# Weight loads of nine phases issued and awaited inside the block of the norm, shift or routing before them

## The chip, the core and the metric

The kernel is one program on one core of a Trainium2 chip. The core has five engines that run their own instruction streams: TensorE (PE), VectorE (DVE), ScalarE (ACT), GpSimd (POOL) and SyncE (SP), which here only issues DMAs and waits. The metric is the device time of one execution in microseconds, lower is better; the figure quoted is the median of several executions.

## The reference

Four transformer layers over 4096 tokens of width 128 (float32). `x` stays as [128, 4096], features on partitions, in on-chip memory. Cut to what matters:

```python
def _layernorm(x):                       # mean and variance over the 128 features
    return (x - m) / jnp.sqrt(v + 1e-5)

xn = _layernorm(x); x = x + L0_attn(xn) + L0_ffn(xn)   # attention across the 16 heads of a token;
                                                       # a 2-layer local-attention transformer as "ffn"
xn = _layernorm(x); x = x + L1_attn(xn) + L1_ffn(xn)   # causal attention; 8 experts, top 2
xn = _layernorm(x); x = x + L2_attn(xn) + L2_ffn(xn)   # retention with decay; 8 experts, top 2
xn = _layernorm(x); x = x + L3_attn(xn) + L3_ffn(xn)   # latent attention across heads; switch ffn

def shift_token(t):                      # in L0_ffn, ahead of each attention and each feed-forward
    t1, t2 = jnp.split(t, 2, axis=-1)    # features 64..127 come from the token before
    t2 = jnp.pad(t2, ((0, 0), (1, 0), (0, 0)))[:, :-1]
    return jnp.concatenate([t1, t2], axis=-1)

# L0_ffn, one of its 2 layers
h = shift_token(x); x = x + window_attention(h)
h = shift_token(x); h = layernorm(h) * lg + lb
a, g = jnp.split(h @ w1 + b1, 2); x = x + (a * gelu(g)) @ w2 + b2
```

The switch feed-forward first routes: logits, softmax, the best expert of each token, a running count against the capacity, and the gate as a row over the tokens.

## The kernel before

`build_program` (L2541) runs eight phases one after the other. Each phase is a function that takes tensors in on-chip memory, semaphores and one or more blocks (`with nc.Block()`). A block gives each engine a piece of code; at its end all five engines meet in a barrier, and no engine starts the next block before all have finished this one. A `Scope` (L34) frees what a phase took: where it had semaphores, they are cleared and there is one more barrier (L46). No scheduler moves anything: the order on each engine is the order written in its piece of the block.

Phases have weights of their own, fetched by `load_phase` (L59) with one DMA each on SyncE's queue; each load adds 16 to the semaphore `landed` when it has arrived. Nine phases pass `load_phase` a function `meanwhile`, work that does not need the weights. For these `load_phase` makes one block in which SyncE issues the loads and the other four engines do nothing (L70), calls `meanwhile()`, which opens blocks of its own, and then makes a block in which SyncE waits for `landed` (L75). `meanwhile` is

- `layernorm` (L83) for the head-wise attention (6 loads), the narrow attention (7), the retention (14) and the latent attention (11). It works in eight chunks of 512 columns: TensorE centres by a matrix product, ScalarE squares, TensorE sums, ScalarE takes the root, VectorE inverts it, TensorE spreads it over the partitions, VectorE multiplies;
- `shift_tokens` (L2002) for the two window attentions (7 loads each, 2336 KB or 2.39 MB by the page's list of DMA issues): VectorE copies one half of the features, ScalarE the other half shifted by one token, GpSimd clears the first column;
- `shift_tokens` and then `layernorm` for the two gated feed-forwards `geglu` (L2407, 4 loads each);
- `route` (L981) for the switch feed-forward (L1520, 3 loads).

The window attention has a further small block behind its loads (L2070), in which VectorE multiplies a table just loaded by the gains, and then its main block (L2088), in which SyncE at first zeroes buffers in device memory. The very first load (L2556) and the two expert phases, which load inside their main block, are not of this kind. Tiles named `a_...` belong to an attention, `f0w_`, `f0g_` and `f0n_` to the window attention, the gated layer and its norm, `ln_` to a norm ahead of an attention, `f_ht` is the shifted input. Layers share names.

Of the kernel before, what the change touches and what calls it, by code (L numbers as in the profile page):

```python
# [58 lines left out]
def load_phase(s, loads, meanwhile=None):  # L59


    nc = s.nc
    landed = s.sem(f"landed{len(s.sems)}")

    def start(sp):
        for dst, src in loads:
            sp.dma_start(dst, src).then_inc(landed, 16)

    if meanwhile:
        with nc.Block() as block:  # L70
            @block.sync
            def _(sp):
                start(sp)
        meanwhile()
    with nc.Block() as block:  # L75
        @block.sync
        def _(sp):
            if not meanwhile:
                start(sp)
            sp.wait_ge(landed, 16 * len(loads))  # L80


def layernorm(nc, name, src, dst, tables, gain=None, shift=None):  # L83

    centre, average, eps_col, ident = tables
    CB = CH // P
    with ExitStack() as ctx:
        s = Scope(nc, ctx, name)
# [10 lines left out]

        with nc.Block() as block:  # L100
            @block.tensor
            def _(pe):
# [877 lines left out]

def route(nc, name, gate, tables, xn, kind, rows, rows_f=None):  # L981

# [6 lines left out]
    with ExitStack() as ctx:  # L989
# [23 lines left out]

        with nc.Block() as block:
            @block.tensor
            def _(pe):
# [503 lines left out]
def switch_ffn(nc, name, w, c, xn, res, gate, tables):  # L1520


    with ExitStack() as ctx:
# [3 lines left out]
        load_phase(s, [(we[:], w["we"]), (be[:], w["be"]), (ones3[:], c["onesb"][0:3])],  # L1527
                   lambda: route(nc, name + "r", gate, tables, xn, "switch", rows))
        y = s.sb("y", [P, 2, CH])
# [471 lines left out]

def shift_tokens(nc, name, src, dst):  # L2002

    HALF = D // 2
    with ExitStack() as ctx:
        s = Scope(nc, ctx, name)
        moved = s.sem("moved")
        seqs = lambda t, lo, hi: t[lo:hi].rearrange("p (b n) -> p b n", b=BATCH)
        with nc.Block() as block:
            @block.vector  # L2010
            def _(dve):
# [467 lines left out]
def local_transformer(nc, name, w, c, xn, res, norm_tables, ln, blank):  # L2479

    with ExitStack() as ctx:
        s = Scope(nc, ctx, name)
        xf, ht = s.sb("xf", [P, TOK]), s.sb("ht", [P, TOK])
        for l in range(DEPTH):
            wl = {k[1:]: v for k, v in w.items() if k[0] == str(l)}
            src = xf if l else xn

            def shift_and_norm():
                shift_tokens(nc, f"{name}t{l}", xf, ht)
                layernorm(nc, f"{name}n{l}", ht, ht, norm_tables, gain=ln[:, 2 * l:2 * l + 1],  # L2490
                          shift=ln[:, 2 * l + 1:2 * l + 2])

            window_attention(nc, f"{name}w{l}", wl, c, ht, src, xf, lambda: shift_tokens(nc, f"{name}s{l}", src, ht),
                             None if l else blank)
# [46 lines left out]
def build_program(nc, t, out):  # L2541

    with ExitStack() as ctx:
# [24 lines left out]
        def norm(name):  # L2568
            return lambda: layernorm(nc, name, x, xn, norm_tables)

# [93 lines left out]
```

## Time and profile before

| | |
|---|---|
| median of 3 runs | 2959.05 us (2957.01 to 2964.15) |
| the profiled execution | 2952.57 us, its span 2950.7 us |
| busy: PE, DVE, ACT, POOL | 2251.8 (76%), 1875.4 (64%), 1353.2 (46%), 1218.6 us (41%) |
| mean granted clock of TensorE | 0.885 of full speed |
| DMA, mean over the span | 33 GB/s; HBM read 52.54 MB, written 39.78 MB |

"Busy" counts the time in which an engine executes; waits at semaphores and barriers, branches and the issuing of DMAs don't count. The shares are means over phases with different limits. SPq is SyncE's queue: a row of it is the time that it takes to issue one or more DMAs, not the transfer. In the timeline, what stands in brackets is how long the engine sat idle before the row and what released it.

### The profile page before, as it was taken

The numbers are of one execution on the slowest core, as the hardware profiler recorded it, in microseconds if no ns is written. First come the engines' busy times: TensorE is split into PE (matmuls) and PEld (weight loads), VectorE is DVE, ScalarE is ACT, GpSimd is POOL, SyncE is SP. The second block draws the span as 40 slices with busy tenths as digits, with TensorE's granted clock in tenths as the row PEclk, the third lists the DMA queues.
The fourth block names the chain that finished last, engine by engine and source line by source line (L and its number), as shares of the span: only waits on it lengthen the run. The fifth ranks groups of instructions, "written<-read, shape, count | busy, mean of one in ns | idle before, by whom it ended". The sixth has DMA issues, their size and how long they took to land. (4 is left out here: it accounts for less than half of the span.)

```text
span 2950.7 us, 51713 instructions
## 1 busy us (share of the span) xinstructions
PE 2251.8 (76%) x18792; PEld 1484.5 (50%) x18792; DVE 1875.4 (64%) x3121; ACT 1353.2 (46%) x3160; POOL 1218.6 (41%) x1107
## 2 busy tenths in 40 slices
PE   5775888878788878567877888678688758767886
PEld 4664555553455553322222222568556558746764
DVE  4997777733777743478686774434366445438993
ACT  1111788843688852246565666345124247411211
POOL 3663666610566620122222211453332072428990
PEclk8998999979899989779999887789799679977997
DMA  1001100000000000302020200242200132200000
GB/s 37 1 1 62 48 2 2 1 9 32 1 2 2 2 8 0 81 12 66 23 66 23 66 23 2 94 117 68 88 2 2 53 104 86 58 26 1 1 1 30
DMA packets 92996, 95.99 MB, mean 33 GB/s; under 512 B 14380, under 2 KB 74574, under 8 KB 91726
## 3 DMA queue, kind: packets, MB, share of 16 engines
q1 hardware_dynamic: 62094, 64.81, 7.4%
q0 software_dynamic: 8192, 16.79, 2.0%
q10 hardware_dynamic: 22464, 11.14, 1.3%
q8 instruction: 150, 2.46, 0.4%
q14 instruction: 96, 0.79, 0.1%
HBM read 52.54 MB, written 39.78 MB: 31 GB/s over the span
## 5 line engine op out<-in xcount | busy, mean ns | idle before, releaser
L509 ACT ACTIVATE a_pr<-a_st 128x512 f32<-128x512 f32 (+1 forms) x512 | 267.1, 576 | 223.7 <-PE a_st L401 222.1
L632 DVE TENSOR_REDUCE a_tops<-a_ab 128x8 f32<-128x1024 f32 (+1 forms) x240 | 262.3, 1146 | 123.9 <-PE a_ab L308 120.3
L824 PE MATMUL a_ct_ps<-a_ident,a_pv 128*128 128x128 f32 x2048 | 256.3, 286 | 86.1 <-DVE a_pv L950 86.1
L824 PEld LDWEIGHTS a_ct_ps<-a_ident,a_pv 128*128 128x128 f32 x2048 | 244.5, 199 | 116.0 <-DVE a_pv L950 113.7
L2223 ACT ACTIVATE f0w_ex<-f0w_sv_ps,f0w_shift,f0w_rnorm 128x128 f32<-128x128 f32 x512 | 228.8, 468 | 71.7 <-DVE f0w_shift L2373 71.7
L308 PE MATMUL a_ab<-a_kx,a_qx 48*128 48x128 bf16 (+3 forms) x1152 | 158.0, 307 | 117.7 <-DVE a_tops L632 47.0
L1316 ACT ACTIVATE f_wc<-f_wall 128x772 f32 x170 | 143.6, 847 | 153.4 <-PE f_y_ps L1262 150.6
L401 PE MATMUL a_st<-a_qx,a_kx 51*128 51x512 bf16 (+3 forms) x768 | 200.7, 361 | 3.2 <-ACT a_pr L509 1.8
L417 PE MATMUL a_ob<-a_pr,a_vq 128*32 128x512 f32 (+3 forms) x1536 | 191.3, 573 | 10.6 <-ACT a_osum L483 10.0
L2298 POOL TENSOR_TENSOR f0w_rnorm<-f0w_clipped,f0w_minus_half 128x16 f32<-128x16 f32 x64 | 188.2, 2941 | 22.6 <-DVE f0w_clipped L2333 22.3
L1371 POOL DMA_INDIRECT f_yg<-slots_y,f_slots x128 | 121.6, 950 | 182.1 <-DMA slots_y<-f_y 133.5
L579 POOL TENSOR_SCALAR_AFFINE_SELECT a_pr<-a_pr 128x512 f32<-128x512 f32 x128 | 81.5, 637 | 275.7 <-ACT a_pr L509 205.9
L1252 PE MATMUL f_h_ps<-f_xT,f_wc 128*128 128x128 f32 x1360 | 189.1, 284 | 5.1 <-DVE f_xT L1450 5.1
L1363 POOL DMA_INDIRECT slots_x<-f_xt,f_slots x128 | 123.3, 964 | 155.4 <-DVE f_slots L1435 117.0
L2305 POOL TENSOR_TENSOR f0w_ex<-f0w_ex,f0w_inv 128x512 f32<-128x512 f32 x128 | 133.2, 1041 | 116.5 <-DVE f0w_inv L2382 116.5
L1252 PEld LDWEIGHTS f_h_ps<-f_xT,f_wc 128*128 128x128 f32 x1360 | 173.5, 200 | 7.8 <-DVE f_xT L1450 6.7
L919 POOL TENSOR_TENSOR a_prod<-a_qkv 128x2048 f32<-128x2048 f32 x32 | 144.1, 4506 | 70.6 <-ACT a_qkv L856 70.6
L927 DVE TENSOR_REDUCE a_sp_ps<-a_prod 128x256 f32<-128x2048 f32 x64 | 146.2, 2284 | 29.3 <-POOL a_prod L919 29.1
L2104 PE MATMUL f0w_qk_ps<-f0w_wqkv,f_ht 128*128 128x512 f32 x256 | 129.5, 631 | 33.5 <-PEq L2070 26.4
L868 ACT ACTIVATE a_ct<-a_ct_ps 128x128 f32<-128x128 f32 x64 | 17.8, 278 | 296.4 <-PE a_ct_ps L824 296.4
L308 PEld LDWEIGHTS a_ab<-a_kx,a_qx 48*128 48x128 bf16 x1152 | 58.7, 100 | 188.0 <-DVE a_tops L632 93.4
L950 DVE TENSOR_TENSOR a_pv<-a_sp_ps,a_qkv 128x2048 f32<-128x2048 f32 x64 | 146.6, 2291 | 2.2
(328 smaller groups left out, 5347.0 us busy)
## 6 DMA issues: line engine op xcount, KB each, us to landing
a_stacked<-a_part SPq DMA_DIRECT2D x48, 256.0 KB, 3.8
f_xin<-slots_x SPq DMA_DIRECT2D x38, 256.0 KB, 3.4
slots_y<-f_y ACTq DMA_DIRECT2D x38, 256.0 KB, 2.6
f_wall<-in_f_wall SPq DMA_DIRECT2D x2, 3088.0 KB, 10.7
a_kx<-a_stacked SPq DMA_DIRECT2D x32, 192.0 KB, 3.5
a_qx<-a_stacked SPq DMA_DIRECT2D x32, 192.0 KB, 4.6
slots_x<-f0w_zeros SPq DMA_DIRECT2D x1, 3008.0 KB, 16.1
slots_x<-f0w_zeros SPq DMA_DIRECT2D x2, 1216.0 KB, 11.9
```

The source lines that it names most:

```text
L308: return nc.tensor.matmul(out[:, at * P:(at + n) * P], q[:, g, qb * P:qb * P + P], k[:, g, kb * P:(kb + n) * P], start=True, stop=True, sk ...
L401: mm = nc.tensor.matmul(st[:, n % STB, x * (CH - at):(x + 1) * (CH - at)], kx[r:r + M_ROW + 3, u % RING, g, kb * P:kb * P + P], qx[r:r + M ...
L417: mm = nc.tensor.matmul(ob[32 * h:32 * h + 32, at:CH], vq[:, u // QUADS % 2, kb, 4 * (u % QUADS) + h], pr[:, i % PRS, h, at:CH], start=kb ...
L509: nc.scalar.activation(pr[:, i % PRS, e, at:CH], st[:, n % STB, 0:CH - at], ACT.Exp, scale=SCALE8).then_inc(exp_done, 1)
L632: nc.vector.tensor_reduce(out, ab[:, sl, :, 0:cols].rearrange("p j (a n) -> p j a n", n=P), AX.X, ALU.max).then_inc(ab_read["dve"], 1)
L824: mm = nc.tensor.matmul(ct_ps[:, 0:P], pv[:, i % 2, g].rearrange("p h d -> p (h d)"), ident[:], start=g == 0, stop=g == HEADS - 1)
L919: nc.gpsimd.tensor_tensor(prod[:, i % 3], q3, k3, ALU.mult).then_inc(prod_ready, 1)
L927: nc.vector.tensor_reduce(score, prod[:, i % 3], AX.X, ALU.add).then_inc(scored, 1)
L950: nc.vector.tensor_tensor(pv[:, i % 2], pgh, vgd, ALU.mult).then_inc(pv_ready, 1)
L1252: mm = nc.tensor.matmul(h_ps[:, t % HR, j], wc[:, t % WR, j * P:j * P + P], xT[:, b % 2, k], start=True, stop=True)
L2223: e = nc.scalar.activation(ex[:, sl, par, j], sv_ps[:, sl, par, j * P:j * P + P], ACT.Exp, scale=rnorm[:, sl, h:h + 1], bias=shift[:, sl, ...
L2298: nc.gpsimd.tensor_tensor(rnorm[:, i % 2], clipped[:, i % 2], minus_half[:], ALU.pow).then_inc(rnorm_ready, 1)
```

## The change

`load_phase` no longer makes its two blocks where there is a `meanwhile`. It hands two functions to it: `start`, which issues the loads, and `finish`, which waits for them. The new function `sync_loads` makes them SyncE's piece of a block that is there anyway: both in the norm's block for the four norms, both in the route's block, both in the shift's block for the window attentions, and `start` in the shift's and `finish` in the norm's block for the gated feed-forwards. Loads, their order on the queue, their destinations and all the work of the other engines stay as they were. 18 blocks are gone.

```diff
@@ load_phase
+    def finish(sp):
+        sp.wait_ge(landed, 16 * len(loads))
+
     if meanwhile:
+        meanwhile(start, finish)
+    else:
         with nc.Block() as block:
             @block.sync
             def _(sp):
                 start(sp)
-        meanwhile()
-    with nc.Block() as block:
+                finish(sp)
+
+def sync_loads(block, start, finish):
+    if start or finish:
         @block.sync
         def _(sp):
-            if not meanwhile:
+            if start:
                 start(sp)
-            sp.wait_ge(landed, 16 * len(loads))
+            if finish:
+                finish(sp)
@@ layernorm, and in the same way route and shift_tokens
         with nc.Block() as block:
+            sync_loads(block, start, finish)
             @block.tensor
@@ local_transformer
-            def shift_and_norm():
-                shift_tokens(nc, f"{name}t{l}", xf, ht)
+            def shift_and_norm(start, finish):
+                shift_tokens(nc, f"{name}t{l}", xf, ht, start)
                 layernorm(nc, f"{name}n{l}", ht, ht, norm_tables, gain=ln[:, 2 * l:2 * l + 1],
-                          shift=ln[:, 2 * l + 1:2 * l + 2])
+                          shift=ln[:, 2 * l + 1:2 * l + 2], finish=finish)
-            window_attention(nc, f"{name}w{l}", wl, c, ht, src, xf, lambda: shift_tokens(nc, f"{name}s{l}", src, ht),
+            window_attention(nc, f"{name}w{l}", wl, c, ht, src, xf, lambda *sync: shift_tokens(nc, f"{name}s{l}", src, ht, *sync),
@@ build_program, and in the same way switch_ffn with its route
-            return lambda: layernorm(nc, name, x, xn, norm_tables)
+            return lambda start, finish: layernorm(nc, name, x, xn, norm_tables, start=start, finish=finish)
```

On SyncE, from the last load of the first head-wise attention to the first load of the window attention behind it. A branch ends a block or enters one; `a0_landed0` is the semaphore of the loads (semaphores are reused, and the listing names each by its first use), `barrier_..._release` the end of a barrier.

```order
 L67 DMA a_ident<-in_ident 128x128
-L70 UNCONDITIONAL_BRANCH
-L76 UNCONDITIONAL_BRANCH [waits barrier_Pool_Activation_PE_DVE_SP_release]
-L75 UNCONDITIONAL_BRANCH [waits a0_landed0]
-L71 UNCONDITIONAL_BRANCH [waits barrier_Pool_Activation_PE_DVE_SP_release]
+L109 UNCONDITIONAL_BRANCH [waits a0_landed0]
+L84 UNCONDITIONAL_BRANCH [waits barrier_Pool_Activation_PE_DVE_SP_release]
 L67 DMA f0w_wqkv<-in_f_0wqkv 128x1536
```

The end of the issue block (L70) and the entry of the wait block (L76) are gone. The wait for the loads stands directly behind the last load, at the end of the norm's block (L109 in the changed kernel).

On SyncE, from the last load of the second window attention to the first load of the gated feed-forward behind it (the first window attention reads alike).

```order
 L67 DMA f0w_identb<-in_identb 128x128
-L70 UNCONDITIONAL_BRANCH
-L76 UNCONDITIONAL_BRANCH [waits barrier_Pool_Activation_PE_DVE_SP_release]
-L75 UNCONDITIONAL_BRANCH [waits a0_landed0]
-L71 UNCONDITIONAL_BRANCH [waits barrier_Pool_Activation_PE_DVE_SP_release]
+L2020 UNCONDITIONAL_BRANCH [waits a0_landed0]
+L84 UNCONDITIONAL_BRANCH [waits barrier_Pool_Activation_PE_DVE_SP_release]
 L67 DMA f0g_w<-in_f_1w 128x682
```

The wait for the loads moves from a block of its own behind the shift into the shift's block (L2020); the barrier at the release of the shift's semaphores, which no row shows, now lies behind it.

On SyncE, from the last load of the first gated feed-forward to the first load of the next window attention.

```order
 L67 DMA f0g_b<-in_f_0b 128x1
-L70 UNCONDITIONAL_BRANCH
-L76 UNCONDITIONAL_BRANCH [waits barrier_Pool_Activation_PE_DVE_SP_release]
-L75 UNCONDITIONAL_BRANCH [waits a0_landed0]
-L71 UNCONDITIONAL_BRANCH [waits barrier_Pool_Activation_PE_DVE_SP_release]
+L2020 UNCONDITIONAL_BRANCH
+L84 UNCONDITIONAL_BRANCH [waits barrier_Pool_Activation_PE_DVE_SP_release]
+L109 UNCONDITIONAL_BRANCH [waits a0_landed0]
+L84 UNCONDITIONAL_BRANCH [waits barrier_Pool_Activation_PE_DVE_SP_release]
 L67 DMA f0w_wqkv<-in_f_1wqkv 128x1536
```

Here the loads are issued in the shift's block, which ends without a wait (L2020), and the wait comes one block later, in the norm's (L109).

## Rows read from the trace of the kernel before

**Rows 1.** Waits of SyncE's queue: who for whom; us in total, times, longest.

```profile
SPq L75 <- DMA f0w_identb<-in_identb: 1.4, 2, 0.8
```

**Rows 2.** Timeline at the first norm: start us, us, engine, line, operation.

```profile
11.53 0.33 SPq L67 DMA_DIRECT2D a_wqkv<-in_a_wqkv  x1
...
14.44 0.50 PEld L107 LDWEIGHTS ln_cen_ps<-all_x,all_centre 128*128 128x128 f32 x2 [14.44 <-issue]
```

**Rows 3.** Timeline, end of the first norm and start of the head-wise attention.

```profile
37.73 0.69 DVE L171 TENSOR_TENSOR all_xn<-all_xn,ln_bc_ps 128x512 f32<-128x512 f32 x1 [0.21 <-PE ln_bc_ps L123]
39.53 0.42 POOL L886 MEMSET a_bparts<- 96x384 bf16 x1 [39.02 <-POOLq L75]
```

**Rows 4.** Timeline, first window attention: loads, shift, table block, main block.

```profile
274.66 0.33 SPq L67 DMA_DIRECT2D f0w_wqkv<-in_f_0wqkv  x1
...
278.49 3.61 ACT L2016 ACTIVATE f_ht<-all_xn 64x4092 f32<-64x4092 f32 x1 [5.57 <-PEq L70]
...
283.96 0.12 POOL L2073 MEMSET f0w_minus_half<- 128x16 f32 x1 [5.39 <-POOLq L75]
284.00 2.29 DVE L2079 TENSOR_TENSOR f0w_table<-f0w_table,f0w_gains 128x2048 f32<-128x2048 f32 x1 [3.21 <-PEq L75]
...
286.58 0.38 SPq L2094 DMA_DIRECT2D slots_x<-f0w_zeros  x1
286.59 0.50 PEld L2104 LDWEIGHTS f0w_qk_ps<-f0w_wqkv,f_ht 128*128 128x128 f32 x2 [13.32 <-issue]
```

**Rows 5.** Timeline, the two gated feed-forwards: loads, shift, norm's first row.

```profile
619.19 1.11 SPq L67 DMA_DIRECT2D f0g_w<-in_f_0w  x2
...
621.73 3.61 ACT L2016 ACTIVATE f_ht<-f_xf 64x4092 f32<-64x4092 f32 x1 [5.87 <-PEq L70]
...
626.00 1.28 ACT L139 ACT_TABLE_LOAD   x1 [0.67 <-PEq L46]
...
1071.42 0.81 SPq L67 DMA_DIRECT2D f0g_w<-in_f_1w  x2
...
1073.65 3.61 ACT L2016 ACTIVATE f_ht<-f_xf 64x4092 f32<-64x4092 f32 x1 [4.63 <-PEq L70]
```

**Rows 6.** Timeline, narrow attention, retention, latent attention, switch: first load, first work.

```profile
1181.21 0.33 SPq L67 DMA_DIRECT2D a_wqk<-in_a_wq  x1
...
1184.80 0.50 PEld L107 LDWEIGHTS ln_cen_ps<-all_x,all_centre 128*128 128x128 f32 x2 [6.84 <-issue]
...
2106.45 0.34 SPq L67 DMA_DIRECT2D a_wqk<-in_a_wqk  x1
...
2114.20 0.50 PEld L107 LDWEIGHTS ln_cen_ps<-all_x,all_centre 128*128 128x128 f32 x2 [9.72 <-issue]
...
2138.90 0.69 DVE L171 TENSOR_TENSOR all_xn<-all_xn,ln_bc_ps 128x512 f32<-128x512 f32 x1 [0.21 <-PE ln_bc_ps L123]
...
2611.76 0.35 SPq L67 DMA_DIRECT2D a_wqkv<-in_a_wqkv  x1
...
2617.00 0.50 PEld L107 LDWEIGHTS ln_cen_ps<-all_x,all_centre 128*128 128x128 f32 x2 [7.21 <-issue]
...
2892.38 0.33 SPq L67 DMA_DIRECT2D f_we<-in_f_we  x1
...
2894.03 13.00 PEld L1018 LDWEIGHTS f3r_logit_ps<-all_gates,all_xn 128*128 128x128 f32 x64 [3.06 <-issue]
```

**Rows 7.** Windows: stretch, us, busy of five engines, PE clock, DMA share, GB/s.

```profile
2120.00:2122.00 2.00, 2.00 (x12) 1.30 (x13) 0.65 (x2) 0.75 (x2) 0.00 (x0) 0.99 0.01 4
282.60:283.20 0.60, 0.00 (x0) 0.00 (x0) 0.00 (x0) 0.00 (x0) 0.00 (x0) 0.50 0.21 52
619.19:657.26 38.07, 27.48 (x144) 21.10 (x144) 14.67 (x25) 16.31 (x27) 0.10 (x1) 0.72 0.06 15
1071.42:1105.98 34.56, 24.26 (x144) 18.27 (x144) 14.67 (x25) 16.31 (x28) 0.10 (x1) 0.85 0.06 16
1210.00:1700.00 490.00, 359.97 (x2809) 120.75 (x2809) 358.65 (x375) 264.25 (x508) 124.36 (x191) 0.86 0.19 50
```

More of the change, by code:

```diff
@@ L73, in _, with layernorm @@
                 start(sp)
-        meanwhile()
-    with nc.Block() as block:
+                finish(sp)
+def sync_loads(block, start, finish):
+    if start or finish:
         @block.sync
         def _(sp):
-            if not meanwhile:
+            if start:
                 start(sp)
-            sp.wait_ge(landed, 16 * len(loads))
-def layernorm(nc, name, src, dst, tables, gain=None, shift=None):
+            if finish:
+                finish(sp)
+def layernorm(nc, name, src, dst, tables, gain=None, shift=None, start=None, finish=None):
     centre, average, eps_col, ident = tables
@@ L978, with route @@
 NBLK = TOK // P
-def route(nc, name, gate, tables, xn, kind, rows, rows_f=None):
+def route(nc, name, gate, tables, xn, kind, rows, start=None, finish=None, rows_f=None):
     CAP = TOK // EXPERTS
@@ L1014, in route @@
         with nc.Block() as block:
+            sync_loads(block, start, finish)
             @block.tensor
@@ L1527, in switch_ffn @@
         load_phase(s, [(we[:], w["we"]), (be[:], w["be"]), (ones3[:], c["onesb"][0:3])],
-                   lambda: route(nc, name + "r", gate, tables, xn, "switch", rows))
+                   lambda *sync: route(nc, name + "r", gate, tables, xn, "switch", rows, *sync))
         y = s.sb("y", [P, 2, CH])
@@ L1999, with shift_tokens @@
 FF = int(D * 4 * 2 / 3)
-def shift_tokens(nc, name, src, dst):
+def shift_tokens(nc, name, src, dst, start=None, finish=None):
     HALF = D // 2
@@ L2009, in shift_tokens @@
         with nc.Block() as block:
+            sync_loads(block, start, finish)
             @block.vector
```

## Prediction

> **What bounds the kernel now.** I first read the page. TensorE is busy for 76% of the span, VectorE for 64%, and no other engine for more than 50%, so no single engine is the bound. The program is a row of blocks, and every block ends in a barrier of all five engines; a block's length is that of its slowest engine, and the span is the sum of the blocks. There is no slack between blocks: what goes out of one moves everything behind it forward by as much. The page's chain of waits only covers the last block, so it says nothing of this; I read the waits of the DMA-issuing queue instead. Behind the first norm its only waits on weights in L75, the block that waits for them, are two on the last table of the window attention, 1.4 us together [rows 1]. So of the nine phases that load behind a norm, a shift or the routing, seven find their weights landed when they are awaited; two do not.
>
> Then I read the timeline around each of the nine places. At the first one the queue issues six loads from 11.53 on, and TensorE's first weight load of the layer norm comes at 14.44 [rows 2]: 2.91 us in which four engines sit at a barrier while SyncE issues. After the norm VectorE ends at 37.73 + 0.69 = 38.42, and the next phase begins at 39.53 [rows 3]: 1.11 us for two block ends, the clearing of the norm's semaphores and one block that holds only SyncE's wait.
>
> **The issue blocks.** After the change the loads are SyncE's part of the norm's own block. Where SyncE and TensorE begin in one block in this trace they do it together (the zeroing of the slots is issued at 286.58, TensorE starts at 286.59 [rows 4]). So the norm begins where the first load is issued now, and the gain is the distance between these two rows. The places where the work behind is a norm or the routing: 2.91 (first head-wise attention), 1184.80 - 1181.21 = 3.59 (narrow attention), 2114.20 - 2106.45 = 7.75 (retention, 14 loads), 2617.00 - 2611.76 = 5.24 (latent attention, 11 loads), 2894.03 - 2892.38 = 1.65 (switch feed-forward, three loads) [rows 2, 6]. Sum 21.14. In the two gated feed-forwards the loads move into the block of the shift: 621.73 - 619.19 = 2.54 and 1073.65 - 1071.42 = 2.23 [rows 5], and the shift on ScalarE (3.61 us) is longer than the issue of four loads (these 2.54 and 2.23 us, barrier included), so it hides all of it. Sum 4.77. Together 25.91 us. What hides the issue is the norm of some 24 us, the routing of some 30, or the shift; only in the shift is the cover of the same order as what it hides.
>
> **The wait blocks.** In those seven phases the wait moves into the norm's or the routing's block, where it is over long before VectorE is done: even retention's loads, issued from 2106.45, are off the DMA engines by 2120 (share 0.01 from 2120 to 2122 [rows 7]), 13.6 us after the first issue, while the norm takes 24. A removed wait block is worth one block end and one block start. From below: two blocks that follow each other without anything between cost 0.30 (VectorE's table product 284.00 + 2.29 = 286.29, next work 286.59 [rows 4]). From above: the shift's block and the norm's block with the release of the shift's semaphores between them cost 625.34 (621.73 + 3.61) to 626.00 = 0.66 [rows 5], against the 1.11 of [rows 3], which has the same pieces and the wait block: 0.45. The second is the same passage with and without, so I take 0.4, nearer to it. Seven times 0.4 = 2.8 (2.1 to 3.2).
>
> **The two window attentions.** Here the gain does not come. The shift would begin 278.49 - 274.66 = 3.83 us earlier, but it now ends at 282.10, and work only goes on at 283.96 [rows 4]. The passage without a wait on data would be 1.1, so at 283.2; the rest is the wait on 2.39 MB of tables, which are still moving at 282.6 to 283.2 (share 0.21 [rows 7]). Their landing, 283.96 - 0.3 = 283.66, is tied to the first issue (9.0 us after it), and the first issue does not move relative to the block before. After the change SyncE waits for it inside the shift's block, so the release of the shift's semaphores, which now runs while the tables are in flight, comes behind the landing: 0.66 in place of 0.30. Each place then loses 0.36 us instead of gaining; the second one repeats the pattern in 8.98 us where the first takes 9.30. Sum -0.7. Behind SyncE's new wait nothing is queued but its own branch into the next block, and all four others wait for that branch. The bounds: at best the landing does not bind at all, and each place takes 3.61 + 0.66 = 4.27 instead of 9.30 or 8.98, 9.7 us more gain in all; the bytes that are moving until 282.6 exclude most of it. At worst the early shift slows the landing, by no more than the 0.9 us of wait seen.
>
> The Trainium skill (DMA: Bandwidth & Descriptors, Anatomy of one DMA) says that a semaphore only rises when the last byte is confirmed written, and fits a DMA on the GpSimd path as about 2.0 us plus bytes over 436 GB/s, which for 2.39 MB is an estimate of 7.5 us; this trace, on SyncE's path and with seven loads in a row, has 9.0. By that estimate the landing would be at 282.2 and each place would take 8.1 us, a gain of about 2 us in all instead of the loss of 0.7, and the time would be 2928; the rule that the landing is what SyncE waits for agrees with the rows and speaks against a gain at these two places.
>
> **The sum.** 25.91 + 2.8 - 0.7 = 28.0 us. The profiled execution took 2952.57 us (span 2950.71 and 1.86 around it), so it would become 2924.6. The median of the runs shown is 2959.05, 6.48 above the profiled one; nothing in the change touches that difference, so I forecast 2959.05 - 28.0 = 2931.0. The runs spread over 7 us, so this median alone is uncertain by some 3 us.
>
> **Rivals.** (a) The early norm is slower. It would run from its first moment beside its own loads, and without the pause that it has before it now. For it: retention's norm, which starts while the DMA engines are full, takes 2114.20 to 2138.90 + 0.69, 25.39 us, against 23.98 for the first one [rows 2, 3, 6]. Beside busy DMA engines it runs for up to 5.8 us today (2114.20 to 2120), and for 13.6 after the change: in proportion 1.41 x 13.6 / 5.8 = 3.3, so 2 more, and at most 1 us at each of the other six places: the gain falls to 20 and the time is 2939. Against it: the norm behind the shift begins 0.66 us after it, with no pause before it [rows 5].
> (b) The clock gives something on top. Between the feed-forward's end and the narrow attention's norm TensorE's pause shrinks by 3.6 us, before the routing by 1.65, and before retention and latent attention by 7.75 and 5.24; should the higher of its clock's two levels (2.4 GHz against 1.2) last through the shorter pauses, or come back sooner, some 1 to 2 us come off at four places: gain 34, time 2925.
> (c) Slower than before. The clock is granted without regard to the place in the program: the same stretch, from the feed-forward's first load to its first gelu, takes 38.07 us at 0.72 of full clock and 34.56 us at 0.85 [rows 7]. Everything from the first microsecond on is moved against these falls. The place that could cost most is narrow attention, 490 us at 0.86, with TensorE busy for 360 [rows 7]. At 0.86 some 137 of these 490 us are at half clock. A fall to 0.78 is 74 us more at half clock, of which half, 37 us, is lost if TensorE is always what is waited for: 2959.05 - 28 + 37 = 2968. It decides against the change from a clock of 0.80 there on. Against it: three runs of before lie within 7.14 us, so such falls do not vary by that much.
> (d) The change does not do what it says, because a block is kept elsewhere or the landing binds at more places: 2955 to 2959. The order of SyncE's instructions shows two branches fewer at each attention and the loads behind the norm's entry, and the landings of seven places are early.
>
> **Numbers.** Forecast 28 us of gain, 24 to 32 with its unknown costs and the spread of the median, so 2925 to 2937: 0.66. (a), 2937 to 2946: 0.17. (b), 2918 to 2925: 0.09. (c) 0.04, (d) 0.04. A change below 0.3%, 9 us here, can't be told from none. Range for eight in ten: 2920 to 2943. Faster 0.92 (forecast, (b), nearly all of (a)), same 0.05, slower 0.03.
>
> **What would show it.** In the changed profile the norm's first weight load stands within 0.1 us of the first weight issue at the four norms and the routing; the passage from the norm's last VectorE instruction to the next phase is about 0.7 us, not 1.11; the window attentions take 9.3 to 9.7 us from first issue to first work, with SyncE's wait on the last table grown from below 1 us to some 5 us and the queue's waits at L75 gone; the narrow attention's length stays within 5 us. It would be wrong if the first norms grow beyond 25.5 us, if the 1.11 stays above 1.0, or if the clock's mean leaves 0.87 to 0.90.

## The result, and the profile after

The changed kernel takes 2933.41 us (median of 6 runs, 2925.68 to 2935.65) where the kernel before, run beside it, takes 2959.26 us (6 runs, 2956.97 to 2969.88). The medians lie 25.9 us apart. The ratio, which is that of the means (2932.65 to 2961.09), is 0.9904, with a 95% interval of 0.9885 to 0.9923: faster by 28.4 us, and by something from 23 to 34. A second measurement of the same kernel gave 0.9902 (0.9875 to 0.9928), with medians 24.1 us apart. The forecast was 2931.0 us and 28.0 us of gain.

The profiled execution took 2932.99 us. From the page, span and TensorE's first row:

```profile
span 2930.8 us, 51515 instructions
...
PE 2268.0 (77%) x18792; PEld 1484.2 (51%) x18792; DVE 1876.8 (64%) x3121; ACT 1353.3 (46%) x3160; POOL 1218.5 (42%) x1107
```

198 instructions went, all on the sequencers; the work counts are those of before. TensorE is busy 16 us longer for the same matmuls, at a mean clock of 0.879 in place of 0.885; this returns below.

The timeline of the changed kernel at the four norms and the routing that used to have an issue block ahead of them (the counterpart of [rows 2, 6]; columns as there), each with its first load and its first work, and the ends of the first norm and of the retention's (the first is the counterpart of [rows 3]):

```profile
11.97 0.33 SPq L67 DMA_DIRECT2D a_wqkv<-in_a_wqkv  x1
11.97 0.50 PEld L117 LDWEIGHTS ln_cen_ps<-all_x,all_centre 128*128 128x128 f32 x2 [11.97 <-issue]
...
35.79 0.69 DVE L181 TENSOR_TENSOR all_xn<-all_xn,ln_bc_ps 128x512 f32<-128x512 f32 x1 [0.20 <-PE ln_bc_ps L133]
37.22 0.41 POOL L896 MEMSET a_bparts<- 96x384 bf16 x1 [36.70 <-POOLq L46]
...
1175.37 0.33 SPq L67 DMA_DIRECT2D a_wqk<-in_a_wq  x1
1175.38 0.30 PEld L117 LDWEIGHTS ln_cen_ps<-all_x,all_centre 128*128 128x128 f32 x2 [3.37 <-issue]
...
2113.87 0.35 SPq L67 DMA_DIRECT2D a_wqk<-in_a_wqk  x1
2113.88 0.30 PEld L117 LDWEIGHTS ln_cen_ps<-all_x,all_centre 128*128 128x128 f32 x2 [1.89 <-issue]
...
2135.70 0.69 DVE L181 TENSOR_TENSOR all_xn<-all_xn,ln_bc_ps 128x512 f32<-128x512 f32 x1 [0.20 <-PE ln_bc_ps L133]
2137.13 0.95 POOL L1860 MEMSET a_state<- 128x1024 f32 x1 [31.77 <-SPq L1676]
...
2605.46 0.35 SPq L67 DMA_DIRECT2D a_wqkv<-in_a_wqkv  x1
2605.48 0.30 PEld L117 LDWEIGHTS ln_cen_ps<-all_x,all_centre 128*128 128x128 f32 x2 [1.89 <-issue]
...
2874.30 0.33 SPq L67 DMA_DIRECT2D f_we<-in_f_we  x1
2874.31 0.41 PEld L1029 LDWEIGHTS f3r_logit_ps<-all_gates,all_xn 128*128 128x128 f32 x3 [1.41 <-issue]
```

Two things are to be seen. First load and first work stand within 0.02 us everywhere: nothing is left of the issue blocks. And the first norm's last instruction ends at 36.48, the next phase begins at 37.22, 0.74 us where it was 1.11 [rows 3]; behind the retention's norm it is again 0.74 (2136.39 to 2137.13). The second thing is in the brackets and the durations: TensorE's idle time before the retention's norm fell from 9.72 us to 1.89, and its first two weight loads take 0.30 us together where they took 0.50 [rows 6]. TensorE comes back at the higher of its clock's levels. At the first norm, which no work precedes, they still take 0.50. A high start is not the whole of it: the narrow attention's norm starts high as well, but its granted clock is low again from 1.2 to 4.6 us behind its start, and it takes 24.20 us at a mean of 0.93, where it took 24.18 at 0.93 before. The clock, too, returns below.

The first window attention and the first gated feed-forward in the timeline of the changed kernel (the counterpart of [rows 4, 5]):

```profile
273.30 0.33 SPq L67 DMA_DIRECT2D f0w_wqkv<-in_f_0wqkv  x1
...
273.32 3.61 ACT L2028 ACTIVATE f_ht<-all_xn 64x4092 f32<-64x4092 f32 x1 [1.76 <-PEq L46]
...
276.19 0.44 SPq L67 DMA_DIRECT2D f0w_identb<-in_identb  x1
283.13 0.12 POOL L2085 MEMSET f0w_minus_half<- 128x16 f32 x1 [9.72 <-POOLq L46]
283.17 2.29 DVE L2091 TENSOR_TENSOR f0w_table<-f0w_table,f0w_gains 128x2048 f32<-128x2048 f32 x1 [7.54 <-PEq L46]
...
617.44 0.82 SPq L67 DMA_DIRECT2D f0g_w<-in_f_0w  x2
...
617.46 3.61 ACT L2028 ACTIVATE f_ht<-f_xf 64x4092 f32<-64x4092 f32 x1 [3.36 <-PEq L46]
...
621.74 1.28 ACT L149 ACT_TABLE_LOAD   x1 [0.67 <-PEq L46]
```

The shift begins with the first load and is over at 276.93, and still the work behind it begins at 283.13, 9.83 us after the first load, 0.53 later than before (9.30). The second window attention takes 9.87 us, 0.89 more than before. SyncE's waits on DMAs, the counterpart of [rows 1] (who for whom; us in total, times, longest):

```profile
SPq L2020 <- DMA f0w_identb<-in_identb: 11.3, 2, 5.7
...
SPq L109 <- DMA a_ident<-in_ident: 8.7, 2, 7.3
...
SPq L75 <- DMA all_ln<-in_f_ln: 3.9, 1, 3.9
```

The wait on the window attentions' last table grew from 1.4 us to 11.3 us, because SyncE now has nothing to do but wait from the last issue on. The 8.7 us at L109 lie inside norms that go on for longer and cost nothing: a wait in this view is not a loss by itself.

**Where the time came from.** The span can be cut into the nine places (first load to first work of the next phase; for the gated feed-forwards and the switch feed-forward the norm or routing with its passage) and the eight stretches between them. In us:

| | nine places | long stretches | narrow attention and experts 1 |
|---|---|---|---|
| before, profile shown | 246.4 | 2667.1 | 896.4 |
| before, a second profile | 248.8 | 2667.4 | 902.1 |
| changed, profile shown | 211.3 | 2681.0 | 913.6 |
| changed, a second profile | 216.7 | 2682.7 | 910.9 |

At the places the change brings 33.6 us (means), more than forecast. In the stretches that it doesn't touch, 14.7 us went the other way in these profiles, most of it behind the narrow attention's norm. Windows over that stretch (columns as in [rows 7]), the changed kernel, then the kernel before:

```profile
1200.32:2113.87 913.55, 693.24 (x5108) 337.99 (x5108) 551.33 (x768) 460.54 (x877) 273.44 (x371) 0.80 0.19 54
```

```profile
1210.09:2106.45 896.36, 665.61 (x5108) 332.64 (x5108) 550.96 (x768) 460.39 (x877) 273.71 (x371) 0.84 0.20 55
```

VectorE, ScalarE and GpSimd have the same busy time within 0.4 us; TensorE's alone grew, by 28 us, with the granted clock down from 0.84 to 0.80. Whether that belongs to the change is what the experiments had to say.

### The profile page after: what moved, and what is told of

Its sections match the earlier page's. It is cut to its first block and busy times, and to the rows that moved or that the text cites. A ratio compares the mean times of both kernels' runs of the same rounds, so it can differ in the third digit from the quotient of the medians.

```text
span 2930.8 us, 51515 instructions
## 1 busy us (share of the span) xinstructions
PE 2268.0 (77%) x18792; PEld 1484.2 (51%) x18792; DVE 1876.8 (64%) x3121; ACT 1353.3 (46%) x3160; POOL 1218.5 (42%) x1107
## 5 line engine op out<-in xcount | busy, mean ns | idle before, releaser
L427 PE MATMUL a_ob<-a_pr,a_vq 128*32 128x512 f32 (+3 forms) x1536 | 204.6, 610 | 10.6 <-ACT a_osum L493 10.0
L411 PE MATMUL a_st<-a_qx,a_kx 51*128 51x512 bf16 (+3 forms) x768 | 208.0, 379 | 3.0 <-ACT a_pr L519 1.7
L937 DVE TENSOR_REDUCE a_sp_ps<-a_prod 128x256 f32<-128x2048 f32 x64 | 146.2, 2284 | 26.1 <-POOL a_prod L929 25.9
L411 PEld LDWEIGHTS a_st<-a_qx,a_kx 51*128 51x128 bf16 x768 | 58.7, 99 | 190.9 <-ACT a_pr L519 83.7
```

Of the source, the lines that this page charges most:

```text
L411: mm = nc.tensor.matmul(st[:, n % STB, x * (CH - at):(x + 1) * (CH - at)], kx[r:r + M_ROW + 3, u % RING, g, kb * P:kb * P + P], qx[r:r + M ...
L427: mm = nc.tensor.matmul(ob[32 * h:32 * h + 32, at:CH], vq[:, u // QUADS % 2, kb, 4 * (u % QUADS) + h], pr[:, i % PRS, h, at:CH], start=kb ...
L937: nc.vector.tensor_reduce(score, prod[:, i % 3], AX.X, ALU.add).then_inc(scored, 1)
```

## Experiments

Theory: the gain is the issue blocks (25.9 us) and the wait blocks (some 0.4 us each at seven places), less what the landing costs at the two window attentions, plus something from TensorE's clock after shorter pauses. Rivals: the early norms lose to their own loads; the gain or loss sits in the clock's chance.

**The same kernel again** (`after_again`), for the spread.

> The changed kernel once more, for how far one program's profile repeats. Theory 1 (the gain is the removed blocks: 25.9 us of issue, 3.1 us of passages, 1.4 us lost at the window attentions, 27.6 in all; what the profiles show beyond that is the clock's chance): the median is 24 to 31 us below before; the distances from first load to next phase repeat within 0.1 us where the clock is the same, while phases without an edit differ by several us between two profiles of this one program. Theory 2 (the shorter pauses let TensorE start the norms of retention and latent attention at its higher clock, a lasting part of the gain): these two norms again take 22.5 us, not 24.9 to 25.4.

Measured: 2933.72 us, 0.9902 (0.9875 to 0.9928), profiled at 2941.22. All starts, and the passages of 0.73 to 0.74 (0.93 in the gated feed-forwards, 1.09 before the switch feed-forward), repeat; the window attentions take 10.04 and 10.11 us; the norms vary with the clock: latent's took 22.52 us both times, but retention's 24.54 in place of 22.51, against the second theory.

**Only the issue moved** (`e1_issue_inside`), the waits in blocks of their own.

```diff
     if meanwhile:
-        meanwhile(start, finish)
+        meanwhile(start, None)
+        with nc.Block() as block:
+            sync_loads(block, None, finish)
```

> One part alone: the loads are issued inside the norm's, shift's or routing's block, the wait keeps a block of its own behind. Theory 1: all 25.9 us of issue are gained, the passages stay at 1.1 to 1.5 us, the window attentions take 9.3 and 9.0 us from first load to next work as in before; 26 us below before. Theory 2: with the short pauses the norms of retention and latent attention take 22.5 us here too, and the time is up to 5 us lower than theory 1 has it. Rival (the wait blocks are the gain): less than 10 us.

Measured: 2925.19 us, 0.9887 (0.9858 to 0.9915). Starts at zero as in the full change; the passages behind the four norms are back at 1.11 to 1.13. The window attentions take 9.43 and 10.05 us, not the 9.3 and 9.0 expected; retention's norm takes 22.51, latent's 24.22. So the issue alone is enough for a gain of the size of the whole one. That it came out 8.5 us below the full change says nothing: the intervals overlap, and the wait blocks' 3 us can't be told in a median.

**Only the wait moved** (`e2_wait_inside`), the issue in a block of its own.

```diff
     if meanwhile:
-        meanwhile(start, finish)
+        with nc.Block() as block:
+            sync_loads(block, start, None)
+        meanwhile(None, finish)
```

> The other part alone: the loads keep an issue block of their own ahead, the wait moves into the block behind it. Theory 1: the issue blocks still cost their 2.9, 3.6, 7.8, 5.2 and 1.7 us; seven passages fall by 0.4 us each, two window attentions lose 0.4 to 0.9 us each: 1.7 us below before, which can't be told from none. Theory 2: with the long pauses back, the norms of retention and latent attention take 24.9 to 25.4 us. Rival: more than 10 us below before.

Measured: 2954.99 us, 0.9996 (0.9975 to 1.0017): no change that can be told from none. The passages are the short ones (0.74), the first work again comes 2.91, 3.60, 7.32 and 5.24 us after the first load at the four norms, and the window attentions take 9.56 and 10.17 us. Latent's norm took 24.00 us, less than the 24.9 to 25.4 expected. The stretch behind the narrow attention's norm took 909.3 us in this profile: the long form of it also occurs in a kernel that issues as before.

**Empty wait blocks** (`e5_empty_blocks`): the kernel before, with four more blocks behind each of the nine places that hold only the same wait, long fulfilled.

```diff
+    for _ in range(4 if meanwhile else 0):
+        with nc.Block() as block:
+            @block.sync
+            def _(sp):
+                sp.wait_ge(landed, 16 * len(loads))
```

> The kernel before with four more wait blocks behind each of the nine, whose semaphore has long been reached: the price of an empty block. Theory 1: 0.37 to 0.40 us each, so the first passage takes 1.11 + 4 x 0.38 = 2.6 us and the whole 36 blocks 13 to 14 us. Rival (a block costs only its barrier, 0.3, and the rest of the 1.11 was something else): 2.3 us.

Measured: 2980.73 us (one run; the kernel before beside it 2950.69). The passage behind the first norm, in the timeline:

```profile
38.12 0.69 DVE L176 TENSOR_TENSOR all_xn<-all_xn,ln_bc_ps 128x512 f32<-128x512 f32 x1 [0.20 <-PE ln_bc_ps L128]
41.42 0.41 POOL L891 MEMSET a_bparts<- 96x384 bf16 x1 [40.91 <-POOLq L82]
```

It is 2.61 us where it was 1.11 [rows 3]: 0.375 us per block. Over the seven places that don't wait for a landing, 28 blocks added 11.6 us, 0.41 each. The price that I took, 0.4, holds. The window attentions took another 3.0 us; the rest of the 30 us over the run beside it is not in the places (its long stretches took 2683.2 us, 16 more than in the profile shown of before).

**Twice the issues** (`e6_loads_twice` on the changed kernel, `e7_before_loads_twice` on the one before): behind the loads of each of the nine places as many loads of one small column (63 in all) into a tile that nobody reads.

```diff
+        if meanwhile:
+            for i in range(len(loads)):
+                sp.dma_start(extra[:, i:i + 1], SMALL[0]).then_inc(landed, 16)
```

> The changed kernel with as many small extra loads (0.5 KB each into a scratch tile) as each of the nine phases has loads, 63 more, awaited with the others. Theory 1 (SyncE's issue lies wholly beside the norm): the norms of the four attentions and the routing begin and end as before, at no cost; in the gated feed-forwards eight loads take as long as the shift, 3.6 us, so 0 to 0.5 us more there; in the window attentions 14 loads are issued by 6.6 us and land by 9, so 0 to 1 us more. Rival (issuing disturbs the engines beside it): each norm grows with the loads, retention's most.

> The kernel before with the same 63 small extra loads. Theory 1 (in before every load is paid at 0.45 us in the open): the issue blocks grow to twice their length, first norm's start 5.7 us after the first load instead of 2.9, retention's 14.5 instead of 7.8, and 25 us in all over the seven places, while the window attentions take about as long as before, since the landing binds. Rival: less than half of that, because the queue takes small loads faster.

Measured: 2936.95 us for the changed kernel, 3.5 us over its median, and 2985.70 for the one before, 35.0 over the run beside it (one run each). In the second the distance from the first load to the first work doubled: 5.75, 6.91, 16.18, 10.45 and 2.90 us before the four norms and the routing and 4.85 and 4.13 in the gated feed-forwards, 51.2 us where it was 25.9. In the first all of these are still 0 to 0.02 us, but for the latent attention's norm, where TensorE starts 0.28 us ahead of the first load; the shift's block with its passage grows by 0.2 us in the gated feed-forwards (0.91 and 0.88 behind ScalarE's copy in place of 0.67). So at these seven places an issued load costs its time, 25.3 us for 49 more loads or some 0.5 each, only where nobody else works. Where I was wrong: at the window attentions I expected up to 1 us more and both kernels took 2 to 3 more (12.90 and 11.92 us; 12.47 and 11.95), though each added load carries only 0.5 KB. The landing follows the last issue there: SyncE still waits 4.8 us at most behind it, against 5.7 without the extra loads.

**The window attentions' wait in a block of its own** (`e3_window_wait_apart`), the rest as changed.

```diff
+    if meanwhile and wait_apart:
+        meanwhile(start, None)
+        with nc.Block() as block:
+            sync_loads(block, None, finish)
```

> The changed kernel with one part undone: only at the two window attentions the wait has its own block again behind the shift. Theory 1 (the wait in the shift's block puts the release of the shift's semaphores behind the landing): first load to table block takes 9.2 to 9.4 us instead of 9.8 and 9.9. Rival (the tables land later because the shift now reads and writes on-chip memory beside them): it stays at 9.8.

Measured: 2930.38 us (one run), places 9.68 and 9.59 us. With `e1`, which has the same form here, and the others, from the first load to VectorE's product of table and gains (means of both places):

| loads issued | waited for | us | profiles |
|---|---|---|---|
| own block | own block | 9.30 | 2 |
| own block | shift's block | 9.91 | 1 |
| shift's block | own block | 9.73 | 2 |
| shift's block | shift's block | 10.03 | 3 |

The first row and the last don't overlap (9.0 to 9.6 us at four places, 9.9 to 10.2 at six), so the loss at these places is shown. Its division is not: in these means moving the wait in costs 0.3 to 0.6 us, where 0.36 was predicted (the clearing of the shift's semaphores comes behind the landing), and issuing beside the shift costs 0.1 to 0.4, which I had put at zero. But one form alone ranges from 9.5 to 10.1 us (`e1`, its two places), and `e3` with 9.6 and 9.7 lies between what its theory (9.2 to 9.4) and its rival (9.8) said.

**Fewer loads awaited in the shift** (`e4_split_wait`): table and gains are issued first and awaited there, the other five by TensorE, at the start of the main block.

```diff
+        first = [(table[:], ...), (gains[:], ...)]
+        later = [(wqkv[:], ...), (ident[:], ...), (identb[:], ...), (mask[:], ...), (wo[:], ...)]
...
+        meanwhile(start_tables, lambda sp: sp.wait_ge(table_in, 16 * len(first)))
...
+                pe.wait_ge(weights_in, 16 * len(later))
```

> A version meant to beat both: the changed kernel, but in the window attention the table and its gains are loaded first and alone awaited in the shift's block; TensorE waits for the other five loads at the start of the main block. Theory 1 (the window attention's place is bound by the landing of all 2.39 MB): the awaited 1.18 MB land some 5 us after the first issue, so first load to table product takes 5 to 6 us in place of 9.8, TensorE then waits at most 1 us more for the weights, and each of two places gains 3.5 to 4.5 us: 7 to 9 us below the changed kernel. Rival (a fixed landing time of some 9 us, whatever the size): no gain.

Measured: 2918.88 us, 0.9852 (0.9827 to 0.9877), 14.8 below the median of the changed kernel measured beside it (`after_again`), with intervals that just meet (0.9875 to 0.9928). The timeline, first window attention:

```profile
271.13 0.33 SPq L2057 DMA_DIRECT2D f0w_table<-in_win_rope  x1
...
278.83 0.12 POOL L2093 MEMSET f0w_minus_half<- 128x16 f32 x1 [7.59 <-POOLq L46]
278.87 2.29 DVE L2099 TENSOR_TENSOR f0w_table<-f0w_table,f0w_gains 128x2048 f32<-128x2048 f32 x1 [5.41 <-PEq L46]
...
281.45 0.50 PEld L2124 LDWEIGHTS f0w_qk_ps<-f0w_wqkv,f_ht 128*128 128x128 f32 x2 [11.71 <-DMA f0w_wo<-in_f_0wo]
```

and SyncE's waits on these loads:

```profile
SPq L2020 <- DMA f0w_gains<-in_f_0gains: 3.4, 1, 3.4
SPq L2020 <- DMA f0w_gains<-in_f_1gains: 3.3, 1, 3.3
```

7.70 and 7.80 us in place of 9.83 and 9.87: 4.2 us in all. That is less than I expected of the places, since even the two first loads (1.18 MB) land only 6.9 us after the first issue: the seventh load is issued by 274.60, SyncE waits 3.4 us from there, and 278.0 - 271.13 is 6.9. The rest of the 14.8 us is not shown to come from the split: the main phases behind took 331.0 and 330.9 us at a clock of 0.97, against 334.3 and 337.0 at 0.96 and 0.95, but `e9` below has 332.3 twice, and a median of 2920.03, without any split.

**Nobody waits on SyncE** (`e8_consumers_wait`): as the split, gains first; VectorE waits for the two before its product.

```diff
-        meanwhile(start_tables, lambda sp: sp.wait_ge(table_in, 16 * len(first)))
+        meanwhile(start_tables, None)
...
+                dve.wait_ge(table_in, 16 * len(first))
```

> As the split at the window attentions (table and gains awaited in the shift's block, the other five loads awaited by TensorE later), but the gains are issued first, and SyncE waits for nothing: VectorE waits for the two loads in the block that multiplies the table by the gains, TensorE for the other five. My theory: the release of the shift's semaphores and the block's end then lie before the landing again and not behind it, 0.6 us less at each of the two places, so 7.0 to 7.2 us from the first issue to VectorE's product in place of the 7.70 and 7.80, and 1.2 us in the time, 2917 to 2918 if the clock is alike. Rival one: the landing of the table itself decides and comes as late as before (7.0 us after the first issue plus a wake-up), then the places stay at 7.6 to 7.8 and the time is that of the split, 2919. Rival two: the big weights (wqkv, wo) now have the queues earlier or later by the swap of the order and TensorE's wait in the main block grows: main phase above 333 us in place of 331.

Measured: 2921.49 us, 0.9883 (0.9846 to 0.9920): no gain over the split. The timeline, first window attention:

```profile
274.77 0.33 SPq L2057 DMA_DIRECT2D f0w_gains<-in_f_0gains  x1
...
281.82 2.29 DVE L2100 TENSOR_TENSOR f0w_table<-f0w_table,f0w_gains 128x2048 f32<-128x2048 f32 x1 [4.73 <-DMA f0w_table<-in_win_rope]
284.39 13.94 SPq L2115 DMA_DIRECT2D slots_x<-f0w_zeros  x3
284.97 0.50 PEld L2125 LDWEIGHTS f0w_qk_ps<-f0w_wqkv,f_ht 128*128 128x128 f32 x2 [11.60 <-DMA f0w_wo<-in_f_0wo]
```

VectorE's product does come earlier, 7.05 and 7.46 us after the first load where the split had 7.74 and 7.84. But the main block, which SyncE enters at 284.39, now finds its weights missing: TensorE begins at 284.97, 0.58 us later, 10.20 us after the first load (10.60 at the second place), where it began 10.32 and 10.42 us after it in the split. One landing taken off the path left the next one bare. This is the second rival, in place and not in size: I had looked for it in the length of the main phase.

**TensorE busy in the shifts** (`e9_busy_in_shift`): the changed kernel with two throwaway 128x512 products in each of the four shift blocks.

```diff
             sync_loads(block, start, finish)
+            @block.tensor
+            def _(pe):
+                for _ in range(2):
+                    nc.tensor.matmul(idle_ps[:], src[:, 0:P], src[:, 0:CH], start=True, stop=True)
```

> The changed kernel, and TensorE multiplies two throwaway 128x512 fp32 tiles into a PSUM tile that nobody reads in each of the four shift blocks, in which it is idle now (3.61 us of ScalarE's copy, at the window attentions also the wait for the landing). Their results are not used. My theory is that TensorE's pause before a norm sets part of the norm's length (22.5 us after a pause of 1.7 us and 24.4 to 25.4 after one of 7 to 10 us in the runs so far). Then the two norms of the gated feed-forwards, which stand behind the shift, get shorter by 1.5 to 3 us each, from 32.4 to 35.3 us for shift and norm down to 30 to 32, and the time falls by 2 to 5 us against the changed kernel, if the added work does not itself draw a fall of the clock later. Rival: the clock's falls come without regard to such a pause, or by what TensorE has done over a longer past; then shift and norm stay at 32.4 to 35.3 and the time is 2933, or above it by the clock that the added work costs. If the two matmuls outlast the copy the shift block grows beyond 3.61 us, which the trace would show.

Measured: 2920.03 us, 0.9877 (0.9839 to 0.9915), but not by the mechanism. The timeline of the first gated feed-forward:

```profile
613.64 0.30 PEld L2027 LDWEIGHTS f0t_idle_ps<-f_xf 128*128 128x128 f32 x2 [1.41 <-issue]
613.65 3.61 ACT L2035 ACTIVATE f_ht<-f_xf 64x4092 f32<-64x4092 f32 x1 [2.44 <-PEq L46]
...
613.67 1.96 PE L2027 MATMUL f0t_idle_ps<-f_xf 128*128 128x512 f32 x4 [1.25 <-PEq L46]
...
617.93 0.50 PEld L117 LDWEIGHTS f0n_cen_ps<-f_ht,all_centre 128*128 128x128 f32 x2 [3.14 <-issue]
617.96 2.05 PE L117 MATMUL f0n_cen_ps<-f_ht,all_centre 128*128 128x512 f32 x2 [2.34 <-PEq L46]
```

After a pause of 1.25 us the added products run at the higher level (two weight loads in 0.30 us). After 2.34 us more without a product the norm's first two weight loads take 0.50 and two 128x512 products 2.05 us, the lower level. The two places took 33.88 and 33.90 us, inside the 32.4 to 35.3 of the changed kernel. My expectation fell, since two products don't fill the shift; whether a filled shift would do it wasn't tried. Its premise is in doubt too: retention's norm took 24.56 us behind the same short pause of 1.73. In its profile the nine places take 216.3 us, as in the second profile of the changed kernel (216.7), and the long stretches 2662.0 against 2682.7: its lower time lies where it does the same work.

**The kernel before again** (`before_again`).

> The kernel before once more, unchanged, for the spread of what is not the change. By the theory that the gain is 25.9 us of issue blocks, 3.1 us of passages, and 1.4 us lost at the window attentions, with some us from TensorE's clock on top, every structural distance repeats: first load to first work 2.90, 3.58, 7.7, 5.2 us at the four norms with loads (head-wise, narrow, retention, latent) and 1.65 before the routing; passages 1.11, retention's 1.57; window attentions 9.0 to 9.3 us. The clock's part repeats in kind: retention's norm 24.4 to 25.4 us, latent's 24.0 to 25.0, routing 29.5, never 22.5, 22.5 and 27.9 together. What is chance moves: narrow attention with the experts behind it anywhere from 896 to 914 us. Time 2952 to 2962. The rival, that the clock's part is chance too, expects retention's norm at 22.5 in this profile or latent's at 22.5.

Measured: 2955.56 us, 0.9990 (0.9964 to 1.0017), the passages as expected (1.11 and 1.57), the clock's part in kind as well (24.70 and 24.98 us; the routing, at 30.3, longer than the 29.5 expected). Two distances were not: retention's norm began 7.19 us after its first load in place of 7.7, and the first window attention took 9.58 us, beyond 9.3. The norms of retention and latent attention in windows of this kernel, and then of the changed one:

```profile
2127.56:2152.26 24.70, 23.93 (x144) 18.27 (x144) 11.72 (x24) 7.59 (x18) 0.00 (x0) 0.91 0.24 90
2625.34:2650.32 24.98, 24.22 (x144) 18.41 (x144) 11.72 (x24) 7.60 (x18) 0.00 (x0) 0.90 0.01 2
```

```profile
2113.88:2136.39 22.51, 21.75 (x144) 17.47 (x144) 11.73 (x24) 7.60 (x18) 0.00 (x0) 1.00 0.49 176
2605.47:2627.99 22.52, 21.75 (x144) 17.48 (x144) 11.73 (x24) 7.61 (x18) 0.00 (x0) 1.00 0.07 16
```

The same 144 products take 2.2 to 2.5 us less at a granted clock of 1.00 than at 0.90 or 0.91, and this with the DMA engines busy for 0.49 of the time. Over all profiles, by whether the issue block is there (mean length of the norm or routing, us):

| | with issue block (5 profiles) | without (8 profiles) |
|---|---|---|
| retention's norm | 24.92 (24.48 to 25.40) | 23.02 (22.51 to 24.56) |
| latent attention's norm | 24.62 (24.01 to 24.98) | 23.14 (22.51 to 24.29) |
| routing | 29.88 (29.48 to 30.58) | 28.24 (27.87 to 28.87) |
| narrow attention's norm | 24.53 (24.20 to 24.74) | 24.21 (24.20 to 24.22) |
| first norm | 24.73 (23.99 to 25.52) | 24.87 (24.22 to 25.54) |

Where retention's norm is long, its first 4.0 to 5.8 us run at a granted clock of 0.50 and all that follows at 1.00; where it is short, the clock is 1.00 throughout. The pause plays a part: in four of the five profiles with an issue block the clock was at 1.00 when TensorE's pause of 9 to 18 us began and fell inside it, and in none of the eight profiles without did it fall in the 1.7 us. But it isn't the only cause, as the last section shows. In the routing the clock falls 0.2 to 1.2 us behind the start with the issue block and 2.1 to 2.9 without it.

## Why the prediction was right

**The issue blocks, 25.9.** Right: the distances of [rows 2, 5, 6], 25.9 us in that profile and 25.2 to 25.4 in three others, are gone at all seven places in every profile, `e1` has the gain by itself, `e2` has none, and `e7` shows the same blocks grow with the number of loads. The cover that I named (norm, routing, shift) holds even twice the loads in `e6`, but for 0.2 us in each gated shift.

**The wait blocks, 2.8.** 3.1: 0.36 to 0.40 at six places, and 0.83 behind the retention's norm, where the passage was 1.57 and not 1.11. In `e1`, with the wait block kept, that passage is 1.13, so 0.44 of it went with the issue block; why it was longer there is open.

**The window attentions, -0.7.** The sign and the reason were right, the term was mis-sized: -1.5 (0.74 us at each, 9.30 to 10.03). I had derived "landing, then release of the shift's semaphores" and put the early issue at nothing; the table of the four forms suggests that the landing itself comes a little later when the loads are issued beside the shift, but doesn't show it. The estimate of 8.1 us per place that stands beside the term in the prediction is further off. The 9.3 to 9.7 us forecast for the places were 9.8 to 10.1, the wait of some 5 us is 5.7.

**Rival (a), the slower early norm: refuted.** Retention's norm ran in 22.5 us with its fourteen loads in flight, and the first norm is 0.1 us from where it was, in the mean. It did pass the 25.5 us that I had named as a sign of being wrong (25.54 in one profile), but it takes 25.52 in one with the issue block too (`e7`), so the sign was badly chosen.

**Rival (b), the clock: true in the mean, and left out of the sum.** The norms and the routing behind shortened pauses gained 1.9 + 1.5 + 1.6 + 0.3 us, less 0.1 at the first, 5.2 together, near the low end of the 4 to 8 that I gave it. With 0.09 it had too small a chance: in [rows 6] the weight load behind the longest pause stands at 0.50, a row that I used only for its time. In the single profile it is not certain: two retention norms of eight and three latent norms of eight stayed long without the issue block. The places sum to 25.9 + 3.1 - 1.5 + 5.2 = 32.7, and the profiles' places, 33.6, agree.

**Why the time then fits 28.** This isn't shown, and the fit is in part luck: the sum left out 5.2 us. The interval (23 to 34 us) holds 28 and 32.7 alike, so no loss need be sought. If there is one, it lies in the long stretches, 14.7 us longer in two profiles of the changed kernel than in two of before. Against its being the change: `e1` and `e9`, with the same issues, have 2662.6 and 2662.0 us there, `e2` and `e5`, which issue as before, 2678.9 and 2683.2, and the means of five profiles with issue blocks and six without (the two splits aside, whose stretches begin elsewhere) are 2672.7 and 2673.0. The narrow attention alone took 645.9 to 652.5 us in six of thirteen profiles and 660.5 to 664.3 in the other seven, in both forms, and nothing between; what sets it is open. My sentence that its length stays within 5 us was wrong for the first pair of profiles (645.9 and 663.8) and says nothing of the change. Rival (c), a loss by the clock, didn't come; its price was also miscounted: a fall from 0.86 to 0.78 over 490 us puts 2 x 0.08 x 490 = 78 us more at half clock, not 74, and costs 39, not 37.

## What to carry to other kernels

Where blocks end in barriers, DMA issues belong into a block in which another engine works: alone they cost SyncE's issue time, some 0.5 us per load, in full, and each block around nothing but a wait 0.4 us. A wait may move into the block before only where the landing is early. Where it isn't, order the loads by who needs them first and let the later consumer wait for its own: at the two window attentions that brought 4.2 us against the merged wait. After taking a landing off the path, look for the next one.

## What the runs showed of the hardware

The last load of a window attention lands about 5 us behind the end of its own issue even where it is one small column, with 2.39 MB issued ahead of it (`e6`, 4.8 us at most), and 1.18 MB of the table and the gains needed 6.9 us from the first issue on, with five more loads issued behind them.

The Trainium skill (DMA: Bandwidth & Descriptors, Anatomy of one DMA), by its fit for a DMA on the GpSimd path, would give an estimate of 4.7 us for 1.18 MB; the 6.9 us of this trace, on SyncE's queue, differ.

TensorE's clock after a pause has no single edge. It was at 2.4 GHz (two weight loads in 0.30 us) behind 1.25 us without a product in a shift and behind 2.57 us before the narrow attention's norm, though there it fell 1.2 us into the norm; it was at 1.2 GHz (0.50 us) behind 2.34 us without a product in a shift (`e9`), where it had been high until then. Before the retention's norm, in the eight profiles without the issue block, the pause is 1.7 us, and the level was high behind it in six of them. In the other two, of which this is one (`after_again`, timeline), the first product is at the lower level:

```profile
2116.24 1.19 PE L117 MATMUL ln_cen_ps<-all_x,all_centre 128*128 128x512 f32 x1 [1.72 <-PEq L46]
```

The pause didn't bring that fall. Windows of the same profile, over the end of the experts before the pause, the norm's first 4 us and its rest (the clock is the number behind the five engines):

```profile
2090.00:2114.50 24.50, 11.33 (x48) 10.46 (x48) 5.90 (x24) 0.00 (x0) 13.23 (x14) 0.50 0.16 41
2116.21:2120.30 4.09, 4.06 (x5) 1.84 (x6) 0.69 (x1) 2.08 (x3) 0.00 (x0) 0.50 0.75 173
2120.40:2140.74 20.34, 19.61 (x140) 16.42 (x138) 11.03 (x23) 5.52 (x15) 0.00 (x0) 1.00 0.40 159
```

The clock was low for 24 us ahead of the pause, in which TensorE was busy for 11.33 us, and stayed low into the norm. In the profile shown of the changed kernel it was low at the end of the experts too, and rose 2.1 us before the norm, in their last work. So what a short pause buys depends on the level at which the work before it ends. For contrast, in the kernel with the issue block (`before_again`) the level was high as the pause began at 2118.7 and fell inside it:

```profile
2118.80:2121.70 2.90, 0.00 (x0) 0.00 (x0) 0.62 (x1) 0.00 (x0) 0.00 (x0) 1.00 0.16 17
2121.80:2131.90 10.10, 4.30 (x5) 1.85 (x6) 0.69 (x1) 2.08 (x3) 0.00 (x0) 0.50 0.93 341
```
